# Four residual graph layers on 96 nodes: the residual rows stay in PSUM from the output projection to the end

## What was changed

The residual is no longer added by VectorE. `x` and the four bias rows are loaded into one tile of 100 rows and split into two fp32r tiles `x_hi` and `x_lo`. Before the o products, TensorE writes `x + bo` into the three PSUM parts by products with a selection matrix (`pick[:, 0]`, an identity plus a row for `bo`), and all later layers go on adding to the same banks: nothing starts them anew. The sparse layer's bias and the last bias enter by products with `pick[:, 1]` and `pick[:, 2]`, the bias of the W layer by products of the column sums of `A2` (`sum_r`, 65 rows) with `b_l2r`. Statistics and `u` read PSUM, and the last step is a copy and no longer an addition. The sparse layer's `u` is transposed by a product with the scaled identity, so that its product can add to the bank directly, and GpSimd's three additions go. `u` is now written in three parts, the one of columns 0 to 255 first.

The two halves of the iv rows (`v2`) are copied out of PSUM by ScalarE and no longer by VectorE. ScalarE splits W chunks 2 and 3 before the square root of the sparse layer; VectorE splits o chunk 3 before the second half of the attention bias. `keep_busy` is called three times, with 5, 8 and 8 products, before with 8 and 2.

```diff
-KEEP_BUSY = (8, 2)
-BIAS_ROWS = 36
+KEEP_BUSY = (5, 8, 8)
+ROWS = N + 4
...
-        xa = sb("xa", [N, D])
+        xa = sb("xa", [ROWS, D])
+        x_hi = sb("x_hi", [ROWS, D], f32r)
+        x_lo = sb("x_lo", [ROWS, D], f32r)
         u = sb("u", [N, D])
-        y_sb = sb("y_sb", [N, D])
...
+                if c == ("iq", 1):
+                    sp_.wait_ge(ev("x_parts"), 1)
+                    for r in (0, 32, 64):
+                        sp_.dma_start(b_l2[r:r + 1, :], bias_rows[2:3, :]).then_inc(ev("l2_in"), 16)
...
-            act.wait_ge(ev("brow_in"), 32)
-            act.activation(brow_r[:], brow[:], ACT.Copy).then_inc(ev("brow_hi"), 1)
+            act.wait_ge(ev("x_in"), 16)
+            act.wait_ge(ev("rows_in"), 16)
+            act.activation(x_hi[:], xa[:], ACT.Copy).then_inc(ev("x_hi"), 1)
...
-            for i, bank in enumerate((4, 7)):
-                act.wait_ge(ev("l1b_mm"), i + 1)
-                act.activation(y_sb[:, i * HALF:(i + 1) * HALF], ps[0:N, bank, :], ACT.Copy).then_inc(ev("l1b_rows"), 1)
+            act.wait_ge(ev("l2_in"), 48)
+            act.activation(b_l2r[:], b_l2, ACT.Copy).then_inc(ev("b_l2_hi"), 1)
...
-            pool.wait_ge(ev("l1b_rows"), 2)
-            for i in range(3):
-                if i == 2:
-                    pool.wait_ge(ev("u1"), 1)
-                pool.wait_ge(ev("stats1"), i + 1)
-                pool.tensor_tensor(xa[:, SL[i]], xa[:, SL[i]], y_sb[:, SL[i]], ALU.add).then_inc(ev("x2_part"), 1)
...
+
+            def evacuate_v2(hf, name):
+
+                act.wait_ge(ev("iv_half"), hf + 1)
+                act.activation(v2[:, hf * HALF:(hf + 1) * HALF], y_ps(y_slot["iv"])[:, hf, :],
+                               ACT.Copy).then_inc(ev(name), 1)
+
+            evacuate_v2(0, "v2a")
+            split(("o", 3))
             leading("attn", z_t, 2, range(2))
-            split(("o", 3))
+            evacuate_v2(1, "v2b")
+            split(("W", 0))
             leading("attn", z_t, 2, range(2, 4))
-            split(("W", 0))
             split(("W", 1))
 
             act.wait_ge(ev("tables"), 2)
             act.activation(table[:], eps_t[:], ACT.Sqrt).then_inc(ev("tables"), 1)
+            split(("W", 2))
+            split(("W", 3))
             root(1)
             act.wait_ge(ev("tr_u1"), 1)
             act.activation(u1t[:], ps[0:N, 4, 0:N], ACT.Copy).then_inc(ev("u1t"), 1)
-            split(("W", 2))
             root(2)
             leading_ps("ah2", KT, 2)
-            split(("W", 3))
...
-            dve.wait_ge(ev("brow_hi"), 1)
-            lo_rows = slice(BIAS_ROWS - 4, BIAS_ROWS)
-            dve.tensor_tensor(brow_r[lo_rows, :], brow[lo_rows, :], brow_r[lo_rows, :].bitcast(f32),
-                              ALU.subtract).then_inc(ev("brow_lo"), 1)
-            dve.tensor_tensor(pick_r[:], ident[0:BIAS_ROWS, 0:2].unsqueeze(2).broadcast_to((BIAS_ROWS, 2, N)),
-                              ident[0:BIAS_ROWS, 32:34].unsqueeze(2).broadcast_to((BIAS_ROWS, 2, N)),
-                              ALU.add).then_inc(ev("brow_lo"), 1)
-            dve.tensor_copy(pick_b2[:], ident[0:4, 3:4].broadcast_to((4, N))).then_inc(ev("brow_lo"), 1)
+            dve.wait_ge(ev("x_hi"), 1)
+            dve.tensor_tensor(x_lo[:], xa[:], x_hi[:].bitcast(f32), ALU.subtract).then_inc(ev("x_parts"), 1)
+            dve.tensor_tensor(pick[:, 0, :], ident[0:ROWS, 0:N], ident[0:ROWS, N:N + 1].broadcast_to((ROWS, N)),
+                              ALU.add).then_inc(ev("x_parts"), 1)
+            for i, r in ((1, 1), (2, 3)):
+                dve.tensor_copy(pick[:, i, :], ident[0:ROWS, N + r:N + r + 1].broadcast_to((ROWS, N)))\
+                   .then_inc(ev("x_parts"), 1)
...
-            for i, bank in enumerate((4, 7)):
-                dve.wait_ge(ev("bo_mm"), i + 1)
-                dve.tensor_tensor(xa[:, i * HALF:(i + 1) * HALF], ps[0:N, bank, :], xa[:, i * HALF:(i + 1) * HALF],
-                                  ALU.add).then_inc(ev("x_bo"), 1)
...
+            dve.wait_ge(ev("b_l2_hi"), 1)
+            dve.tensor_tensor(b_l2r[32:33, :], b_l2[32:33, :], b_l2r[32:33, :].bitcast(f32),
+                              ALU.subtract).then_inc(ev("b_l2_lo"), 1)
...
-            dve.tensor_copy(sum_row[:], ps[0:4, 2, 0:N]).then_inc(ev("a2_sum"), 1)
+            link(dve.tensor_copy(sum_r[:], ps[0:DH + 1, 2, 0:N]))
+            dve.tensor_tensor(sum_r[DH:DH + 1, :], ps[DH:DH + 1, 2, 0:N], sum_r[DH:DH + 1, :].bitcast(f32),
+                              ALU.subtract).then_inc(ev("a2_sum"), 1)
...
-            dve.wait_ge(ev("iv_half"), 1)
-            dve.tensor_copy(v2[:, 0:HALF], y_ps(y_slot["iv"])[:, 0, :]).then_inc(ev("v2a"), 1)
...
+            split(("o", 3))
...
-            split(("o", 3))
...
-            dve.wait_ge(ev("x_bo"), 2)
             for i in range(3):
                 dve.wait_ge(ev("o_part"), i + 1)
-                link(dve.tensor_tensor(xa[:, SL[i]], part_ps(i), xa[:, SL[i]], ALU.add))
-                bn(1, i, xa[:, SL[i]]).then_inc(ev("stats1"), 1)
+                bn(1, i, part_ps(i)).then_inc(ev("stats1"), 1)
...
-            dve.tensor_scalar(u[:, 0:N], xa[:, 0:N], mv[:, 1, 0:1], 0.0, ALU.subtract, ALU.max).then_inc(ev("u1"), 1)
-
+            dve.tensor_scalar(u[:, 0:N], part_ps(2)[:, 0:N], mv[:, 1, 0:1], 0.0, ALU.subtract, ALU.max)\
+               .then_inc(ev("u1"), 1)
+            reciprocal_std(1)
+            dve.tensor_scalar(a_s[:], ident[0:N, 0:N], rstd[:, 1:2], None, ALU.mult).then_inc(ev("as_l1"), 1)
             for i in range(2):
-                dve.wait_ge(ev("x2_part"), i + 1)
-                bn(2, i, xa[:, SL[i]])
-            reciprocal_std(1)
-            dve.wait_ge(ev("x2_part"), 3)
-            dve.wait_ge(ev("l1_mm"), 1)
-            dve.scalar_tensor_tensor(out=xa[:, 0:N], in0=ps[0:N, 5, 0:N], scalar=rstd[:, 1:2], in1=xa[:, 0:N],
-                                     op0=ALU.mult, op1=ALU.add).then_inc(ev("x2"), 1)
+                dve.wait_ge(ev("l1b_mm"), i + 1)
+                bn(2, i, part_ps(i))
             dve.wait_ge(ev("x2"), 1)
-            link(bn(2, 2, xa[:, SL[2]]))
-
-            def norm_and_scale(i, xt, at, key):
+            link(bn(2, 2, part_ps(2)))
+
+            def norm_and_scale(i, at, key):
 
                 aggregate(i, 3)
                 dve.wait_ge(ev(f"mv{i}"), 1)
-                for hf in range(2):
-                    s = slice(hf * HALF, (hf + 1) * HALF)
-                    if hf:
+                for n, part in enumerate(U_ORDER):
+                    if n == 1:
                         reciprocal_std(i)
                         dve.tensor_scalar(a_s[:], at[:], rstd[:, i:i + 1], None, ALU.mult).then_inc(ev(f"as_{key}"), 1)
-                    dve.tensor_scalar(u[:, s], xt[:, s], mv[:, i, 0:1], 0.0, ALU.subtract, ALU.max)\
+                    dve.tensor_scalar(u[:, SL[part]], part_ps(part), mv[:, i, 0:1], 0.0, ALU.subtract, ALU.max)\
                        .then_inc(ev(f"u_{key}"), 1)
 
 
-            norm_and_scale(2, xa[:], a2t, "ah2")
+            norm_and_scale(2, a2t, "ah2")
...
             for i in range(3):
                 dve.wait_ge(ev("W_part"), i + 1)
-                x3 = dve.tensor_tensor(xa[:, SL[i]], part_ps(i), xa[:, SL[i]], ALU.add)
-                if i == 2:
-                    x3.then_inc(ev("x3"), 1)
-                    dve.wait_ge(ev("x3"), 1)
-                else:
-                    link(x3)
-                link(bn(3, i, xa[:, SL[i]]))
-
-            norm_and_scale(3, xa[:], a3t, "ah3")
+                link(bn(3, i, part_ps(i)))
+
+            norm_and_scale(3, a3t, "ah3")
...
                 dve.wait_ge(ev("W2_part"), i + 1)
-                dve.tensor_tensor(xa[:, SL[i]], part_ps(i), xa[:, SL[i]], ALU.add).then_inc(ev("result"), 1)
...
+            def into_parts(rows, of, parts, start=False):
+
+                for i in parts:
+                    _, c0, c1 = PARTS[i]
+                    last = mm(part_ps(i), rows, of[:, c0:c1], start, False, shared=True)
+                return last
...
-            def bias_first(rows):
-
-                for i, (_, a, b) in enumerate(PARTS):
-                    mm(part_ps(i), rows, brow[0:4, a:b], True, False)
-
-            residual_layer("o", "attn", ev("attn_l"), ev("o_part"), True, between=lambda: attention(range(2, 4)))
-
+            pe.wait_ge(ev("x_parts"), 4)
+            pe.wait_ge(ev("v2a"), 1)
+            into_parts(pick[:, 0, :], x_hi, range(3), start=True)
+            into_parts(pick[:, 0, :], x_lo, range(3))
+            residual_layer("o", "attn", ev("attn_l"), ev("o_part"), between=lambda: attention(range(2, 4)))
+
+            for i in range(2):
+                pe.wait_ge(ev("stats1"), i + 1)
+                into_parts(pick[:, 1, :], x_hi, (i,))
+                into_parts(pick[:, 1, :], x_lo, (i,)).then_inc(ev("l1b_mm"), 1)
             keep_busy(KEEP_BUSY[0])
             pe.wait_ge(ev("u1"), 1)
```

(78 more changed lines are left out.)

## The program it belongs to

```python
h = relu(layernorm(x));  x = x + attention(h, mask) @ wo.T + bo        # q, k, v, iq, ik, iv, o: seven 1024x1024 weights
h = relu(layernorm(x));  x = x + h @ W_sparse.T + bias                  # 1536 edges, only the first 96 columns are touched
h = relu(layernorm(x));  x = x + A2 @ (h @ W.T + b)                     # W 1024x1024
h = relu(layernorm(x))
x = x + A3 @ (relu(A3 @ (h @ W1) + b1) @ W2) + b2                       # W1 1024x256, W2 256x1024
```

## Where the time went without the edit

| what | value |
|---|---|
| time, two runs | 141.21 and 141.79 us |
| the profiled execution | 140.27 us, of which the profile's span is 138.3 us |
| mean granted TensorE clock of that execution | 0.975 |
| TensorE (PE) busy | 126.5 us, 91% |
| VectorE (DVE) busy | 85.6 us, 62% |
| ScalarE (ACT) busy | 53.3 us, 39% |
| GpSimd (POOL) busy | 30.4 us, 22% |
| weight transfers | 36.34 MB, 65.5% of the DMA engines' time |
| chain of work that ended last | PE 60%, DMA 14%, DVE 13%, issue 5%, ACT 4% |

### Its profile

How to read it: one execution, slowest core, us unless ns; L and a number is a source line. 1 busy time by engine, 2 the same in 40 slices (tenths; PEclk the granted TensorE clock), 3 DMA queues, 4 the chain that set the end, 5 groups by cost and what they waited for, 6 DMA issues and landing times.

```text
span 138.3 us, 4090 instructions
## 1 busy us (share of the span) xinstructions
PE 126.5 (91%) x1815; PEld 109.5 (79%) x1815; DVE 85.6 (62%) x159; ACT 53.3 (39%) x90; POOL 30.4 (22%) x58
## 2 busy tenths in 40 slices
PE   3899999799999997998989998999997999999881
PEld 3898999799889996997987764688883888786860
DVE  4788999641951705326616569519998499177741
ACT  4274301402657005002946790719507296004110
POOL 4047899200786000000260000000043000000000
PEclk9999999999999999999999999999999559999999
DMA  5999999999999999999999658900770000000003
GB/s 139 389 385 399 424 415 424 419 415 412 422 370 424 412 422 424 408 424 419 419 379 367 277 173 315 410 24 0 284 322 5 0 0 0 0 0 5 0 0 114
DMA packets 5847, 36.79 MB, mean 266 GB/s; under 512 B 1179, under 2 KB 1276, under 8 KB 1478
## 3 DMA queue, kind: packets, MB, share of 16 engines
q1 hardware_dynamic: 5120, 36.34, 65.5%
q10 hardware_dynamic: 710, 0.20, 0.7%
HBM read 36.14 MB, written 0.39 MB: 264 GB/s over the span
## 4 chain that ended last, share of the span: by engine, by line
PE 60%; DMA 14%; DVE 13%; issue 5%; ACT 4%; DVEq 0%
PE ps L715 60%; DMA raw<-weights 12%; DVE w_lo L459 7%; ACT w_hi L343 3%; DMA xa<-x 2%; DVE stats L492 2%; DVE xa L657 1%; ACT y_sb L388 1%; DVE arena L641 0%; DVE z_t L470 0%; DVE set_a_lo L480 0%; DVE mv L496 0%; ACT arena L405 0%; DVE xa L709 0%; ACT set_b_hi L351 0%
## 5 line engine op out<-in xcount | busy, mean ns | idle before, releaser
L459 DVE TENSOR_TENSOR w_lo<-raw,w_hi 128x2048 fp32r<-128x2048 f32 x14 | 31.6, 2286 | 8.4 <-ACT w_hi L343 8.4
L343 ACT ACTIVATE w_hi<-raw 128x2048 fp32r<-128x2048 f32 x14 | 26.3, 1906 | 23.6 <-DMA raw<-weights 23.6
L715 PE MATMUL ps<-h_t,raw 128*64 128x96 f32 x768 | 33.5, 247 | 1.7 <-issue 0.9
L715 PEld LDWEIGHTS ps<-h_t,raw 128*64 128x64 f32 x768 | 32.2, 137 | 3.0 <-issue 1.7
L715 PE MATMUL ps<-w_hi,set_a_hi 128*96 128x512 f32 (+1 forms) x46 | 15.5, 375 | 0.8 <-DVE set_a_lo L488 0.5
L715 PE MATMUL ps<-w_lo,set_a_hi 128*96 128x512 f32 (+1 forms) x46 | 14.8, 359 | 0.0
L715 PE MATMUL ps<-w_hi,set_a_lo 128*96 128x512 f32 (+1 forms) x46 | 14.6, 355 | 0.0
L715 PE MATMUL ps<-k_t,raw 128*64 128x96 f32 x256 | 11.4, 247 | 1.0 <-DMA raw<-weights 0.7
L715 PEld LDWEIGHTS ps<-k_t,raw 128*64 128x64 f32 x256 | 10.9, 137 | 1.4 <-DMA raw<-weights 0.9
L715 PEld LDWEIGHTS ps<-q_t,raw 128*64 128x64 f32 x256 | 10.8, 137 | 1.1 <-issue 1.1
L715 PE MATMUL ps<-q_t,raw 128*64 128x96 f32 x256 | 11.4, 247 | 0.2 <-issue 0.2
(11 more groups left out here) (146 smaller groups left out, 162.2 us busy)
## 6 DMA issues: line engine op xcount, KB each, us to landing
raw<-weights SPq DMA_DIRECT2D x34, 1024.0 KB, 8.3
xa<-x SPq DMA_DIRECT2D x1, 384.0 KB, 3.4
out<-xa SPq DMA_DIRECT2D x1, 288.0 KB, 2.6
out<-xa ACTq DMA_DIRECT2D x1, 96.0 KB, 2.1
brow<-bias_rows ACTq DMA_DIRECT2D x2, 16.0 KB
bt<-bias_t ACTq DMA_DIRECT2D x1, 24.0 KB, 13.6
ecol_i<-edge_cols ACTq DMA_DIRECT2D x1, 18.0 KB, 3.5
arena<-edge_rows ACTq DMA_DIRECT2D x1, 12.0 KB
```

The lines of the kernel that those rows point to most:

```text
L343: act.activation(w_hi[:, i % SPLIT_RING, s], raw[:, raw_slot(c), s], ACT.Copy)\
L459: dve.tensor_tensor(w_lo[:, i % SPLIT_RING, s], raw[:, raw_slot(c), s], w_hi[:, i % SPLIT_RING, s].bitcast(f32), ALU.subtract)\
L715: return pe.matmul(o, l, r, start=start, stop=stop, skip_group_check=shared)
```

## Expected

Bound by a chain of short dependent steps on VectorE, ScalarE and TensorE, transfers ending before it. 141.5 - 1.0 - 3.0 + 0.6 gives about 138.1 us, with small gains 137.8 us; range 136.2 to 140.6 us.

## Measured

Change in run time: -2.9%.

| | kernel before | changed kernel |
|---|---|---|
| median (lowest to highest) | 141.42 us (140.1 to 143.22, 10 executions) | 137.39 us (135.83 to 138.49, 11 executions) |
| ratio to before | | 0.971, 95% interval 0.967 to 0.976 |
| span of the profiled execution | 138.3 us | 135.8 us |
| its mean granted TensorE clock | 0.975 | 1.000 |
| TensorE busy | 126.5 us | 125.3 us |

The account below looks back on a forecast made before the run.

Parts of the forecast that it names:

- The clock term: W layer's aggregation and W products: TensorE's clock stays up instead of 0.50, gaining 1.3 us and half of 3.5 us, together 3.0 us.
- a thin and broken stretch ahead: Before the W layer's aggregation: gaps and four-row products, which the change fills with fp32r products and eight dummies.
- The chain term: Up to the aggregation: without VectorE's additions the o rows' statistics end about 1.4 us earlier; 1.0 us gained.
- The costs: Iv to o turn: x products against the v2 wait, 0.2 us lost; W bias products, at most 0.4 us.
- the last copy and the start: Small gains at the kernel's last copy and its start, taking the forecast from about 138.1 to 137.8 us.
- The other side: Clock still falls in or after the sparse layer: 141.1 us, not faster by 2%; chance of within 2% 0.28.

## Review

### Why the prediction was right

The forecast was 137.8 us, 3.7 us less than before, and 137.39 us was measured. The main cause of the outcome is TensorE's clock. In the kernel before, the mean granted clock was below 1.00 in 40 of 41 executions (about 0.975 in 23, about 0.964 in 17); in the profiled one, at 0.975, it fell to half, 1.2 of 2.4 GHz, for about 7 us from 107.7 us on. With the change it stayed at full in 12 of 12. The number that shows it: the kernel before was run with the two sets of four-partition bias products replaced by identity products of the same length that nobody reads ("dummies"; the two biases are left out of the sums), and with four more dummies near the end. It took 137.94 us at full clock in six of six executions, and its tail, from the transposes of the attention probabilities to the end, 61.31 us, against 64.50 us in the kernel before and 61.35 us in the changed one.

**The clock term, 3.0 us: right.** In the kernel before the W layer's aggregation took 2.83 us at a granted clock of 0.50; from its start to the first W product it was 2.76 us, and from the first to the last W product 12.93 us. In the kernel before with the thin stretches filled, at full clock, these two are 1.47 us and 11.18 us, so the clock was worth 1.29 + 1.75 = 3.0 us in the profiled executions. The reason given, a thin and broken stretch ahead, was right as to the thin products of the W layer: putting four-partition products in place of the full ones in the changed kernel, columns and length unchanged, made the clock fall in seven of ten executions (median of those 139.9 us). What the prediction did not see is that the last layer's stretch, with the same kind of products, is a second place. In the profiled execution of the kernel before the clock stayed up there. But when only the first stretch was filled (together with the short gap before it), ten of twelve executions were still below full clock, and the trace of one of them showed the fall in the last layer, at 0.50 from 123.5 to 130 us. The change fills that stretch too; with thin products put back there alone, five of six executions of the changed kernel were below full clock.

The Trainium skill, in "TensorE: Matmul & The Clock Gate", Part 1, says that the default state is throttled, that activity releases the throttle, and that the monitor's window runs free of the kernel. By this the result may differ from one execution to the next, and the runs agree: the same program with thin products ran three times at 1.00 and seven times below. The page lists the low state as that of an idle array; here TensorE was busy in 3.16 of the 3.50 us ahead of the fall, and it fell all the same, so the measurement decides.

**The chain term, 1.0 us: right in size, for another reason.** From the last o product to the aggregation the change gained 6.56 - 5.35 = 1.21 us. The prediction put it down to VectorE's additions, without which the statistics would end 1.4 us earlier. Measured from the start of the last o product, VectorE began `u` 1.63 us sooner (after 1.05 us instead of 2.68 us), but most of this is not the additions. These are lines of the kernel before, where the last o product starts at 101.17 us:

```profile
93.98 6.69 DVE L459 TENSOR_TENSOR w_lo<-raw,w_hi 128x2048 fp32r<-128x2048 f32 x3
...
100.58 0.68 DVE L657 TENSOR_TENSOR xa<-ps,xa 96x512 f32<-96x512 f32 x1
...
103.85 0.29 DVE L663 TENSOR_SCALAR u<-xa,mv 96x96 f32<-96x96 f32 x1
...
104.20 0.29 PE L936 MATMUL ps<-ident,u 96*96 96x96 f32 x1 [0.57 <-DVE u L663]
```

and these of the changed kernel, where it starts at 102.01 us:

```profile
94.81 4.49 DVE L467 TENSOR_TENSOR w_lo<-raw,w_hi 128x2048 fp32r<-128x2048 f32 x2
...
103.06 0.31 DVE L664 TENSOR_SCALAR u<-ps,mv 96x96 f32<-96x96 f32 x1
```

Before, VectorE split three weight chunks in a row and came to its first addition only at 100.58 us, with the o products nearly over. The change moves one split ahead of the second half of the attention bias, so that VectorE is done in time and waits for TensorE. With a pass of 0.69 or 0.42 us put back before each of the six statistics in the changed kernel, `u` began after 1.51 us: the passes are 0.46 us of the 1.63 us, and by the traces the moved split is most of the rest, though it was not run apart.

Nor did these passes cost anything: that version took 137.2 us, with the sparse layer's first product 2.54 us after the last o product, as without them. TensorE's own work ends last there, six bias products and five dummies. Without the five dummies the product starts after 1.89 us and the tail takes 60.76 us, still at full clock. In the kernel before, where TensorE waited 0.57 us for `u`, it was 3.03 us, so 0.49 us of the 1.21 us were gained here. The other 0.7 us lie between the sparse product and the aggregation. They are read from the trace and were not run apart: the sparse product is added in PSUM, without the 0.32 us step on VectorE, and the fill before the aggregation is eight dummies, where it was bias products of about the same length and two dummies.

**The costs, 0.6 us: twice as large.** From the transposes to the last o product 0.19 us were lost (0.2 forecast): 0.99 us for x against 0.67 us of the wait for v2 and a little more. The W bias products cost 109.64 - 109.09 = 0.55 us (at most 0.4 forecast). Two were not forecast. `u` is now read from PSUM: 512 columns take 0.74 us and 256 take 0.48 us, where 512 columns from SBUF took 0.48 us, and the aggregation takes 1.80 us where it takes 1.54 us at the same clock with `u` from SBUF. And the eight dummies after the W products cost 0.23 us more than the bias products did. Together 0.19 + 0.55 + 0.26 + 0.23 = 1.23 us, which cancels the chain's 1.21 us. The version of the kernel before with its thin stretches filled shows the same: against it the changed kernel gains 0.90 us from the last o product to the aggregation and 0.10 us in the W products, and loses 0.23 us before the last o product and 0.81 us from the aggregation to the first W product. In whole times it is 137.94 against 137.39 us, but the start of the tail scatters by almost 2 us between profiles, so the 0.55 us between them is not shown to be a difference.

On the reading of `u`, the Trainium skill says in "VectorE: DVE Perf Modes", Why PSUM operands drop a tier, that a PSUM operand holds fp32 work at the basic rate. The trace agrees: 0.74 us from PSUM against 0.48 us from SBUF for the same 96x512.

**The sum is in part luck.** The 0.3 us for the last copy and the start has no support in the traces: from the last W2 product to the end it is 3.29 us in both kernels. The tails differ by 64.50 - 61.35 = 3.15 us, less than the 3.7 us forecast, and nearly all of it is the clock. The measured difference of 4.0 us is larger, probably because the median of the kernel before also counts executions that lost more than the profiled one (in 40 executions made beside the experiments, the median was 142.64 us at a clock of 0.964 and 140.74 us at 0.975). That the transfers end before the change acts is not so either: in the kernel before the DMA engines are busy at seven tenths in the slices from 97 to 104 us. But TensorE waits for no transfer from 84 us on, so nothing in the sum depends on it.

**The other side.** The strongest way not to be faster was said to be a clock that falls all the same, 141.1 us. It did not happen in 12 executions, but versions of the changed kernel with thin products show that it was the right danger: two of six executions with thin products in the last layer took 141.2 and 141.4 us.

### What to carry to other kernels

Before shortening a chain, look at TensorE's clock in every execution and not in one profile: a mean of 0.975 instead of 1.00 cost this kernel about 3 us of 141, more than all the steps that the change took off its chain. In this kernel small bias products with few partitions were poor fill just before a dense stage. Fold such products into ones that use more of the array (here 65 and 100 partitions), or put full dummies there, in each stretch that has them: with one stretch filled, ten of twelve executions were still below full clock. Before crediting a removed step, look at what else kept its engine late, here a weight split of 2.2 us. And when a chain gets shorter, count its dummies again: five of them hid 0.65 us that VectorE had gained.

### What was not expected of the hardware

- The clock fell behind work that kept TensorE busy: 2.0 us of four-partition fp32 products (three calls) against 2.0 us of 128-partition ones of the same number of columns (eight calls) made the difference between seven of ten executions below full clock and none of twelve.
- The fall differs from one execution to the next. Mean clocks come in steps, about 0.988, 0.975 and 0.964, and the times with them: for the kernel before 138.22 us at 1.00 (one execution), 140.74 us at 0.975 and 142.64 us at 0.964 (medians).
- A mean clock can hold more than one fall. One profiled execution, of the kernel before with the first stretch filled, had a mean of 0.963 and was at 0.50 both in the last layer and from 55 to about 58 us, where the weights still stream.
- TensorE idle for 1.68 us in the same place, in place of the full products, left the clock at 1.00 in three of four executions. Why this should be kinder than thin products is open, and four executions are few.
